# Rows of the q-emb contraction reordered for the q8 load, and x loads and out stores issued by POOL

### What is the reference?

```python
x = x + L0(gn(x))      # L0: x * sigmoid(qsim(mean(x)) @ fc_w.T + fc_b)
x = x + L1(gn(x))
# L1:
h = relu(bn(conv1x1(x, conv1_w)))                       # 512 -> 128
q = bn(conv1x1(h, q_w)); k = softmax(conv1x1(h, k_w)); v = bn(conv1x1(h, v_w))
pos = conv2d(v, emb)                                    # 15 x 15, 16 keys x 32 values
out = einsum('bhkn,bkv->bhvn', q, einsum('bkm,bvm->bkv', k, v)) \
    + einsum('bhkn,bkvn->bhvn', q, pos)
return relu(bn(conv1x1(relu(bn(out)), conv3_w)) + x)    # 128 -> 512
```

### Which lines change?

The 128 rows of `q8`, of `emb`, of the part mask and of `rep` are put in another order within each of the three ranges 0 to 47, 48 to 95 and 96 to 127. Before, a range holds its 16 keys once for each copy (copy outer, key inner); now the copies of a key stand side by side (key outer, copy inner). The q8 load's source pattern changes in the same way. The loads of x and the stores of out leave SP and are issued by POOL, in line with its adds: after the adds of unit u it waits for them, stores unit u, then waits for the store of unit u - 1 and loads the unit that takes that slot, 12 units ahead. Two of VectorE's statistics are taken in other steps. The setup loads the constants in the new order.

```diff
+PARTS = ((0, 3), (48, 3), (96, 2))
...
             def q8_load(u, *after):
                 wait_each(sp, *after)
-                for lo, n, part in ((0, 3, 0), (48, 3, 1), (96, 2, 2)):
-                    src = bass.AP(qparts_d.tensor, u * (3 * QPART) + part * QPART, [[0, n], [HD * UN, DK], [1, HD * UN]])
+                for part, (lo, n) in enumerate(PARTS):
+                    src = bass.AP(qparts_d.tensor, u * (3 * QPART) + part * QPART, [[HD * UN, DK], [0, n], [1, HD * UN]])
                     sp.dma_start(q8[lo:lo + DK * n, u % 2, :, :].rearrange("p h n -> p (h n)"), src
                                  ).then_inc(s_q8[u % 2], 16)
...
-            def load_next(b, u):
...
-            def store(b, u):
...
-            def phase_a(b, prev, ahead=True):
-                if prev:
-                    store(b - 1, 6)
-                if ahead:
-                    for u in range(3):
-                        load_next(b + 1, u)
+            def phase_a(b):
                 v_store(b, 0)
                 v_store(b, 1)
-                if prev:
-                    store(b - 1, 7)
                 win_load(0, v_landed(b, 0), v_landed(b, 1))
...
-            def sample(b, last):
-                for s in range(NU):
...
-                    if s >= 2:
-                        store(b, s - 2)
-                    if 3 <= s < 6 and not last:
-                        load_next(b + 1, s + 2)
...
         # VectorE, sample(b, last)
-                    if not last and s not in (2, 3):
-                        stats(b + 1, {1: 4, 4: 5, 5: 6}[s])
+                    if not last and s >= 3:
+                        stats(b + 1, s + 1)
...
         # POOL
+            def store(b, u):
+
+                wait_each(pool, (s_fin, 4 + 4 * (b * NU + u + 1)))
+                pool.wait_ge(s_set, 1)
+                pool.dma_start(dram_unit(out_v, b, u), xslot(b, u)).then_inc(s_st[u % 4], 16)
+
+            def load_ahead(b, u):
+
+
+                nb, nu = (b + 1, u + 4) if u < 4 else (b + 2, u - 4)
+                pb, pu = (b, u - 1) if u else (b - 1, NU - 1)
+                wait_each(pool, (s_x[u % 4], 16 * (2 * b + u // 4 + 3)), (s_st[pu % 4], 16 * (2 * pb + pu // 4 + 1)))
+                pool.wait_ge(s_set, 1)
+                pool.dma_start(xslot(nb, nu), dram_unit(x_v, nb, nu)).then_inc(s_x[u % 4], 16)
+
+            def sample(b, loads, last):
+                for u in range(NU):
                     final(b, u)
+                    if not last and u >= NU - 3 and u < NU - 1:
+                        root(b + 1, u - NU + 3)
+                    store(b, u)
+                    if u < loads and not (isinstance(b, int) and b == 0 and u == 0):
+                        load_ahead(b, u)
```

More of the change, by code:

```diff
@@ L100, in build @@
         g1 = pwf[:, 2048:4096].rearrange("p (c i) -> p c i", c=CC)
-        stg = pwf[:, 4096:4096 + 4680 + C]
+        stg = pwf[:, 4096:4096 + 5320]
         w1n, w3n = stg[:, 0:512], stg[:, 512:1024]
@@ L115, in build @@
         bnh = stg[:, 1992:2024]
+        repn = stg[0:DK, 5192:5192 + P]
         bn = stg[:, 2024:2056].rearrange("p (a b) -> p a b", a=4)
@@ L178, in build @@
         s_cf = sem("s_cf")
-        N_IN = 17
+        N_IN = 21 - 2 + 6
         block = ctx.enter_context(nc.Block())
@@ L230, in _ @@
             for dst, src in ((bn, bnp), (w1n, w1), (w3n.rearrange("p (c v) -> p c v", c=CC),
-                             w3.rearrange("(c p) v -> p c v", p=P)), (wqn, wq), (wkvn, wkv), (embn, emb),
+                             w3.rearrange("(c p) v -> p c v", p=P)), (wqn, wq), (wkvn, wkv),
                              (ang[:, 0:18], qpar), (ang[:, 18:36], qpar), (bits, kbit), (gits, gbit),
@@ L234, in _ @@
                 sp.dma_start(dst, src).then_inc(s_in, 16)
+            for lo, n in PARTS:
+                sp.dma_start(embn[lo:lo + DK * n, :], bass.AP(emb.tensor, emb.offset, [[R * R, DK], [0, n], [1, R * R]])
+                             ).then_inc(s_in, 16)
+                sp.dma_start(mask_s[lo:lo + DK * n, :], bass.AP(mask.tensor, mask.offset, [[0, DK], [3 * DK, n], [1, 3]])
+                             ).then_inc(s_in, 16)
             for h in range(HD):
@@ L239, in _ @@
                 sp.dma_start(bnh[DV * h:DV * h + DV, :], src).then_inc(s_in, 16)
[L241 to L252, removed]
+            for dst, src in zip((gavg_s[:, :], fcb_s[:, :], repn), (gavg, fcb, rep)):
+                sp.dma_start(dst, src).then_inc(s_in, 16)
             sp.wait_ge(s_set, 1)
@@ L296, in win_load @@
                 sp.dma_start(win[:, u % 2, :], src).then_inc(s_win[u % 2], 16)
-            def load_next(b, u):
[L301 to L307, removed]
-            def store(b, u):
-                wait_each(sp, (s_fin, 4 + 4 * (b * NU + u + 1)), (s_st[u % 4], 16 * (2 * b + u // 4 + 1)))
-                sp.dma_start(dram_unit(out_v, b, u), xslot(b, u)).then_inc(s_st[u % 4], 16)
-            def phase_a(b, prev, ahead=True):
-                if prev:
-                    store(b - 1, 6)
-                if ahead:
-                    for u in range(3):
-                        load_next(b + 1, u)
+            def phase_a(b):
                 v_store(b, 0)
                 v_store(b, 1)
-                if prev:
-                    store(b - 1, 7)
                 win_load(0, v_landed(b, 0), v_landed(b, 1))
@@ L331, in phase_a @@
                 q_store(b, 1)
-                if ahead:
-                    load_next(b + 1, 3)
                 v_store(b, 4, v_landed(b, 3))
@@ L336, in phase_a @@
                 q_store(b, 2, q_landed(b, 1))
-                if ahead:
-                    load_next(b + 1, 4)
                 v_store(b, 6)
@@ L341, in phase_a, with sample @@
                 q_store(b, 3, q_landed(b, 2))
-            def sample(b, last):
-                for s in range(NU):
[L345 to L349, removed]
-                    if s >= 2:
-                        store(b, s - 2)
-                    if 3 <= s < 6 and not last:
-                        load_next(b + 1, s + 2)
+            def sample(b):
+                for s in range(6):
+                    if s == 4:
+                        q8_load(6, q_landed(b, 3), (s_cd, b * NU + 5))
+                    else:
+                        q8_load(s + 2, (s_cd, b * NU + s + 1))
                     if s < 5:
                         win_load(s + 2, v_landed(b, s + 3), (s_vo, b * NU + s + 3))
-                    elif s == 5:
+                    else:
                         win_load(7, (s_vo, b * NU + 8))
[L359 to L367, removed]
+            phase_a(0)
+            with sp.Fori(0, NB - 1) as b:
+                sample(b)
+                phase_a(b + 1)
+            sample(NB - 1)
             for s in s_st:
-                sp.wait_ge(s, 16 * (2 * NB + 1))
+                sp.wait_ge(s, 16 * 2 * NB)
         @block.tensor
@@ L754, in _ @@
             dve.wait_ge(s_in, 16 * N_IN)
-            for s in s_st:
-                dve.wait_ge(s, 16)
             v.tensor_copy(sign_s[:, :], signn)
+            for lo, n in PARTS:
+                nl(v.tensor_copy(rep_s[:, lo:lo + DK * n].rearrange("p (k r) -> p k r", r=n),
+                                 repn[:, 0:DK].unsqueeze(2).broadcast_to([DK, DK, n])))
             lk(v.tensor_copy(bn[:, :, 2:3], bnh.rearrange("p (a b) -> p a b", a=4)[:, :, 2:3]))
@@ L1072, in link, with first @@
                 pool.wait_ge(s, n)
[L1075 to L1079, removed]
+            def first():
+                for i in range(4):
+                    v.memset(half[:, 2 * i:2 * i + 2], -0.5).then_inc(s_fin, 1)
+                pool.wait_ge(s_fin, 4)
+                pool.wait_ge(s_set, 2)
+                v.tensor_tensor(bsh[:, :], bsc[:, :], half[:, :], ALU.pow).then_inc(s_scl, 1)
+            for U in range(SLOTS):
+                if U >= 4:
+                    pool.wait_ge(s_x[U % 4], 16 * (U // 4))
+                pool.dma_start(xslot(U // NU, U % NU), dram_unit(x_v, U // NU, U % NU)).then_inc(s_x[U % 4], 16)
+                if U == 3:
+                    first()
             def root(b, k):
@@ L1091, in final @@
                     v.tensor_tensor(o, o, t[:, oc % 2, :], ALU.add).then_inc(s_fin, 1)
-            def sample(b, last):
-                for u in range(NU - 2):
-                    final(b, u)
[L1096 to L1101, removed]
+            def store(b, u):
[10 more added lines that the diff above has]
+                for u in range(NU):
+                    final(b, u)
+                    if not last and u >= NU - 3 and u < NU - 1:
[3 more added lines that the diff above has]
+                        load_ahead(b, u)
             root(0, 0)
             root(0, 1)
-            with pool.Fori(0, NB - 1) as b:
-                sample(b, False)
-            sample(NB - 1, True)
+            sample(0, NU, False)
+            with pool.Fori(1, NB - 2) as b:
+                sample(b, NU, False)
+            sample(NB - 2, 4, False)
```

(1 more changed line is left out.)

### What did one profiled run look like?

One profiled execution on the slowest core, in us unless ns is written; L12 is line 12 of the kernel. 1 busy time (PEld: TensorE's weight loads), 2 busy tenths in 40 slices (PEclk: granted clock), 3 DMA queues, 4 the chain that ended last, 5 costly groups with the idle time before them and its releaser, 6 DMA issues. The chain is left out here.

```text
span 6666.5 us, 222816 instructions
## 1 busy us (share of the span) xinstructions
PE 4951.2 (74%) x92012; PEld 3421.8 (51%) x92012; DVE 2926.1 (44%) x6596; ACT 2696.2 (40%) x4904; POOL 1369.4 (21%) x1097
## 2 busy tenths in 40 slices
PE   4777777777776777777777777777777776777777
PEld 3545555455554555545555555555455554555555
DVE  5444444444444444444444444444444444444443
ACT  1444334343343433334434444333344333433334
POOL 0221122211122111221112211112211122111222
PEclk8888888888898888888888888888888888888888
DMA  3444344443444434444434444344443444434443
GB/s 109 138 133 139 118 145 135 128 147 115 141 138 139 144 118 131 138 144 134 131 122 150 133 136 141 117 144 135 128 148 123 133 140 142 139 117 131 138 125 122
DMA packets 534195, 888.48 MB, mean 133 GB/s; under 512 B 154979, under 2 KB 205283, under 8 KB 533237
## 3 DMA queue, kind: packets, MB, share of 16 engines
q1 hardware_dynamic: 533236, 874.11, 41.9%
HBM read 537.84 MB, written 336.18 MB: 131 GB/s over the span
## 5 line engine op out<-in xcount | busy, mean ns | idle before, releaser
L1091 POOL TENSOR_TENSOR xr<-xr,t 128x512 f32 (+1 forms) x1024 | 1302.2, 1272 | 5119.8 <-DVE t L924 5119.8
L655 ACT ACTIVATE pw<-PB 128x496 f32<-128x496 f32 (+1 forms) x2944 | 1524.1, 589 | 1631.1 <-PE PB L468 1630.3
L922 DVE SCALAR_TENSOR_TENSOR t<-xr,coef,CO 128x512 f32<-128x512 f32 x896 | 668.7, 746 | 1920.0 <-PE CO L422 1847.5
L468 PE MATMUL PB<-q,e 128*128 128x128 bf16 x12288 | 1028.4, 243 | 587.9 <-DMA q<-qparts_d 473.2
L495 PEld LDWEIGHTS VO<-pw,win 128*32 128x32 f32 x65536 | 859.6, 118 | 1106.5 <-issue 1095.7
L468 PEld LDWEIGHTS PB<-q,e 128*128 128x128 bf16 x12288 | 838.9, 110 | 824.3 <-issue 695.1
L495 PE MATMUL VO<-pw,win 128*32 128x48 f32 (+1 forms) x65536 | 1002.7, 215 | 281.9 <-issue 280.6
L432 PE MATMUL CO<-xr,w1s 128*128 (+1 forms) x4096 | 1040.3, 411 | 109.8 <-DVE w1s L902 109.8
L422 PE MATMUL CO<-h,w3t 128*128 128x512 f32 x1792 | 1104.5, 701 | 0.5 <-ACT h L706 0.5
L432 PEld LDWEIGHTS CO<-xr,w1s 128*128 128x128 f32 x4096 | 828.9, 207 | 300.3 <-issue 176.0
L621 ACT ACTIVATE xr<-xr,g (+1 forms) x1024 | 670.4, 714 | 125.6 <-PE CO L432 125.6
(11 more groups left out here) (159 smaller groups left out, 2621.9 us busy)
## 6 DMA issues: line engine op xcount, KB each, us to landing
xr<-in_x SPq DMA_DIRECT2D x256, 1024.0 KB, 9.9
out<-xr SPq DMA_DIRECT2D x256, 1024.0 KB, 11.5
win<-vpad SPq DMA_DIRECT2D x256, 512.0 KB, 6.6
q<-qparts_d SPq DMA_DIRECT2D x512, 192.0 KB
qparts_d<-qp SPq DMA_DIRECT2D x256, 192.0 KB, 4.2
q<-qparts_d SPq DMA_DIRECT2D x256, 128.0 KB
vpad<-vt SPq DMA_DIRECT2D x1024, 16.0 KB
pw<-in_w SPq DMA_DIRECT2D x2, 256.0 KB
```

What stands on the lines that cost most here:

```text
L468: last = mm(PB[f % 3][:, oi * P:(oi + 1) * P], e8[:, oy, d0:d0 + P], q8[:, u % 2, :, o * BLK:(o + 1) * BLK], start=True, stop=True)
L655: nc.scalar.activation(dst, src, ACT.Copy).then_inc(s_pa, 1)
L922: link(v.scalar_tensor_tensor(tt, xs(b, u, oc), coef[:, 0, oc:oc + 1], o[:, :], ALU.mult, ALU.add), s_co, n + 3)
L1091: v.tensor_tensor(o, o, t[:, oc % 2, :], ALU.add).then_inc(s_fin, 1)
```

### How fast was the old version?

| | before |
|---|---|
| median of 3 runs | 6670.32 us |
| profiled execution, its own time | 6668.33 us |
| span of the profile | 6666.5 us |
| mean granted TensorE clock | 0.849 |
| PE / PEld / DVE / ACT / POOL busy | 74% / 51% / 44% / 40% / 21% |
| POOL's add into the slot (L1091) | 1024 times, 1272 ns each |
| SP's hardware queue, share of the 16 DMA engines | 41.9%, 874.11 MB |
| x load, 1024 KB, issue to landing (median) | 9.9 us, 256 times |
| out store, 1024 KB | 11.5 us, 256 times |
| q store, 192 KB | 4.2 us, 256 times |
| win load, 512 KB | 6.6 us, 256 times |

### Did it help?

The kernel now needs 9.3% less time.

The kernel with the change takes 6052.66 us (median of 4 runs, 6043.52 to 6066.18) against 6674.1 us before (now the median of 4 runs): a ratio of 0.9073, 95% interval 0.904 to 0.9107. It is faster by 9.3%. The forecast was 5970 us with a range of 5680 to 6350.

A forecast was written before the change was run, and what follows sets the result against it. TensorE, 74% busy, sets the pace. Taking back 610 us of its waits for q8 and ScalarE, plus 160 us of half-clock matmuls, less 70 us for POOL, nets 700 us: 5970 us, range 5680 to 6350.

The forecast's parts named there:

- The two waits: TensorE: position matmuls' 473.2 us for the q8 load, key/value matmuls' 288.7 us for ScalarE; four fifths of 762 us back, 610 us.
- The reading of the second wait: SP's queue: full for some 8 us behind the six q8 loads, so the q store ScalarE waits for comes late.
- The clock: TensorE behind such waits: matmuls at half the clock; 1 us for each of 164 waits gives 160 us more.
- The step that missed: POOL issuing 512 transfers of x and out in line with its adds: charged 70 us.
- the gain of the rows: TensorE: 610 us from the waits for q8 and ScalarE plus 160 us from matmuls at half clock.
- The feared way to slower: POOL waits for stores, its late adds stall VectorE, then TensorE through `t` buffers: about 6900 us; slower given 0.08.

### Why was the prediction right, and which of its steps missed?

**The main cause.** The change is faster because the q8 load no longer has an outer dimension of 3 or 2. With the rows alone reordered and x and out left on SP, the kernel took 5717.94 us against 6642.24 us, a gain of 13.9%; with x and out issued by POOL and the old rows it was 3.0% slower; the whole change gains 9.3%. And it is the outer size: with the old rows, but each q8 load cut into eight transfers of 16 rows, TensorE's wait for q8 fell from 473.2 to 54.9 us and the time by 9.7%. The Trainium skill (DMA: Bandwidth & Descriptors, "Why a DMA increments its semaphore by 16 and not by 1") says that a transfer is spread over the largest number of engines, at most 16, that divides the slowest dimension of both sides; by that rule 3 or 2 before and 16 in the reordered load and in the pieces of 16 rows. The landing agrees in direction, 10.65 and 10.85 us before and 4.8 us after for a load of 192 KB, though no view shows the engines themselves.

**The two waits.** The prediction said that TensorE's wait for the q8 load (473.2 us) and the key/value matmuls' wait for ScalarE (288.7 us) would go, four fifths of 762 us. With the change they are 10.0 and 71.7 us: 680 us gone where 610 were expected. With the rows alone they are 11.2 and 7.5 us, so all of this gain is had without POOL. The reading of the second wait, that the q8 loads fill SP's queue and so delay the q store, was right: four stores behind six q8 loads took 10.94 us before, 2.25 us after, 2.26 us with the rows alone while x and out were still on SP, and still 11.02 us when x and out had left SP but the q8 load had not changed.

**The clock.** The prediction gave 160 us for matmuls that no longer run at half the clock behind a wait. TensorE's busy time for the same 92012 matmuls fell from 4951.2 to 4794.4 us, 157 us, and the granted clock rose from 0.849 to 0.899; with the rows alone it fell to 4694.3 us, 257 us less, at 0.912. So the 160 us meet the 157 by chance: the term was too small for what the rows give back, and POOL's part takes 100 us of it away again.

**The step that missed: POOL's part.** The prediction charged 70 us for letting POOL issue x and out in line with its adds, and counted it a help that SP no longer meets x and out. Its sum had no term for TensorE's waits with no named releaser, 280.6 us at the value windows (the matmuls of `pw` with `win`) before. Against the rows alone the whole change is 5.4% slower (0.9073 over 0.8608), some 310 us of the old 6670 (their difference, 0.0465, times 6670): more than four times the charge. The total came out within 1.4% because the gain of the rows was too small in the sum as well (770 us against a measured 924). Two errors of opposite sign met, so that closeness is luck.

**Where POOL's part loses.** The spans of the profiled executions differ by 362 us (5702.5 with the rows alone, 6064.6 with the change). TensorE's waits with no named releaser at the value windows rise from 252.7 to 449.0 us, 196 us; its busy time rises by 100 us, while the granted clock falls from 0.912 to 0.899 (behind a stop of 3.57 us it was 0.64, and a pair of conv3 matmuls took 2.02 us instead of 1.08); the key/value wait rises from 7.5 to 71.7 us, 64 us. The three make 360 us. Two things bring it about, and each was tried without the other on top of the new rows. With SP still the issuer but an x load behind every store, as the change places them (VectorE's one statistic moved too), the ratio is 0.8899; with POOL the issuer and the loads in the old places it is 0.8864; with neither 0.8608 and with both 0.9073. The Trainium skill (DMA: Bandwidth & Descriptors, "Issuing engines are not separate DMA queues") says that transfers of all issuers run on the same 16 engines and that another issuer saves only the time of issuing. No run here shows that saving: giving x and out to POOL cost time with the new rows (0.9073 against 0.8608) and with the old (1.0302).

**The feared way to slower did not occur.** The prediction's strongest counter-case was that POOL, in order, would hold its adds behind a store's landing and stall VectorE through the `t` buffers. VectorE's wait for POOL's adds is 123.7 us with the change and 136.4 us with the rows alone, and POOL stood 60.7 us in all before its loads. POOL's busy time rose by 391 us for 512 transfers, in time that it had to spare.

**What the unnamed waits are.** They end with the arrival of instructions. In the trace's list of DMA packets the queue that the page calls instruction moved 796 packets of 16.4 KB (13.04 MB). Of the 250 stops at the value windows with the change 249 end between 1.1 and 1.7 us after such a packet has landed, 1.40 us at the median; with the rows alone it is 237 of 237, again 1.40 us. A moment taken at random would do so 8 times in 100. With the change more of these packets come late: 96 stops last over 2 us and make 279 us, against 22 stops and 53 us with the rows alone.

**What stays open.** Why the packets come later with POOL's part was not isolated. The x loads are a likely part: with the change, 191 of the stops have an x load under way in the 2 us up to their packet and last 2.03 us on average, the other 59 last 1.03 us; with the rows alone it is 114 stops of 1.28 us and 123 of 0.87 us. How busy the 16 DMA engines are does not explain the difference between the kernels: in the 3 us before these packets their mean busy share (the packets' time over 16 engines) was 0.92 with the rows alone and 0.89 with the change. Nor does a second queue as such: with ScalarE's hardware queue in POOL's place the wait was 273.8 us. That kernel took 0.8936 of the old time all the same, most of it through TensorE's busy time (122 us more than with the rows alone) and the key/value wait (92 us more).

### What carries over to other kernels?

Look at the outermost dimension of every transfer on the path: a broadcast written as copies outside and rows inside can cost twice the landing time (10.65 against 4.8 us here), and it holds up everything behind it in the queue. A late transfer may be late because of the one issued before it, so read the issuing queue's own timeline before moving other traffic away. When a change has two parts, price each from what waits for it; here TensorE showed no wait for x or out, VectorE's statistics waited 14.7 us in all for x, and moving the two cost some 310 us on top of the new rows. And look at the waits with no named releaser too: a change of the traffic can make them longer.

### What did the runs show of the hardware that was not expected?

- A DMA queue pushes back on its issuer: behind six slow loads four small stores took 10.94 us to issue instead of 2.25 us.
- TensorE can stop for its own instructions: 249 of the 250 unnamed stops at the value windows end about 1.4 us after a 16.4 KB packet of the instruction queue has landed, and they make 449.0 us with the change.
- With the old q8 load, TensorE's wait for it rose from 473.2 to 644.0 us when x and out moved to POOL's queue. Why was not shown.
- POOL's queue moved the same x and out in larger packets: 536.90 MB in 139264 packets, 3855 bytes each. On SP's queue, in the kernel with the rows alone, the same transfers made up 270336 packets (543540 less the 273204 that stay with the change), 1986 bytes each.
- A store issued by POOL occupies it for 0.78 us at 1 MB. Over the whole run VectorE's tensor_scalar took 601 ns on average, against 586 ns before and 583 ns with the rows alone.
